# Second attention of a gated two-layer block: other orders within a group, and key blocks written by ScalarE

### Which function is being tuned?

```python
x = x + tanh(g_xattn[0]) * L0_xattn(layernorm(x), ctx)      # 16 heads of 128
x = x + tanh(g_ffn[0]) * L0_ffn(layernorm(x))               # 64 experts, 8 per token, and a shared one
x = x + tanh(g_xattn[1]) * L1_xattn(layernorm(x), ctx)      # 16 heads of 16
x = x + tanh(g_ffn[1]) * L1_ffn(layernorm(x))               # 8 experts, 2 per token, and a shared one

# routing of L0_ffn
scores = sigmoid(x @ router_weight.T); sc = scores + e_bias
group_scores = top_k(sc.reshape(n, 8, 8), 2).sum(-1)
topk_idx = top_k(where(in the best 4 groups, sc, 0), 8)

# L1_xattn: the first 48 context rows (main) and the last 16 (dca) have softmaxes of their own
q = ln(x @ Wq + bq, qn_w, qn_b)                             # ln over the 16 values of a head
k = ln(y_main @ Wk + bk, kn_w, kn_b);  v = y_main @ Wv + bv
k_dca, v_dca = the same of y_dca, with kn_dca_w, kn_dca_b
ctx = softmax(q k.T / 4) v + softmax(q k_dca.T / 4) v_dca
out = ctx @ Wo + bo
```

### What was edited?

The three parts are these.

- In a group of the second attention, VectorE takes the third softmax front and the second back ahead of the next group's projections, and norms all of them later; TensorE transposes the first tile of weights ahead of the projections, and the other orders follow. `k1T` and GpSimd's work on it go: ScalarE writes `k_blocks` straight from the bank in 16 activations, with scale and bias columns that are already masked by head (`key_cols`). GpSimd makes the mask before the routed experts.
- In the prologue the first keys are projected, normalized and written before the first tokens are; VectorE's waits for the last scatter there go.
- The routing's temporaries move from `soft` to `acc_rows`, and the first attention's last two residuals move into the first turn of the routing.

```diff
-        sigs = soft[:, 3, 512:1024].rearrange("p (b n) -> p b n", b=2)
-        keys2 = soft[:, 2, 0:512].rearrange("p (j h e) -> p j h e", j=G, h=2)
-        part = [soft[:, n // 4, (n % 4) * 256:(n % 4 + 1) * 256] for n in range(16)]
...
         rows = ExitStack()
         xw = sb("xw", [P, 2, G, ROW], scope=rows)
         acc_rows = sb("acc_rows", [P, 2, NA, G, DIM], scope=rows)
+        route_t = acc_rows[:].rearrange("p b n j d -> p (b n) (j d)")
+        sigs = route_t[:, 3, 512:1024].rearrange("p (b n) -> p b n", b=2)
+        keys2 = route_t[:, 2, 0:512].rearrange("p (j h e) -> p j h e", j=G, h=2)
+        part = [route_t[:, n // 4, (n % 4) * 256:(n % 4 + 1) * 256] for n in range(16)]
...
-            def key_blocks(i):
-
-                pool.wait_ge(t_ring.free, T4 + TA * i + (TF - 2 if i is first_group else 2))
-                for b in range(2):
-                    for c in range(C):
-                        pool.tensor_tensor(
-                            k_blocks[:, b, c], k1T[:, c, b * SKV:(b + 1) * SKV].unsqueeze(1).to_broadcast([P, 8, SKV]),
-                            head_mask[:].unsqueeze(2).to_broadcast([P, 8, SKV]), ALU.mult).then_inc(k_blocks_ready, 1)
-
-            for n in range(NA):
-                pool.wait_ge(acc_added[n], 16 * 4 * NQ)
+            for e in ("pe", "act", "dve"):
+                pool.wait_ge(done1[e], 1)
             pool.memset(head_mask[:], 1.0).then_inc(mask_step, 1)
...
             pool.memset(ctx1T[:], 0.0).then_inc(mask_step, 1)
-            key_blocks(0)
-            with pool.Fori(1, NG - 1) as i:
-                key_blocks(i)
-            key_blocks(NG - 1)
+            pool.wait_ge(table_stored, 16 * (NG + 1))
+            pool.wait_ge(zeroed, 16 * NA)
...
+            experts(NQ - 1, True)
...
-            residual(NG - 1, G - 2, one_bank=True)
-            residual(NG - 1, G - 1, one_bank=True)
-            dve.wait_ge(o_read, 2 + NT)
             dve.drain().then_inc(done1["dve"], 1)
...
             dve.wait_ge(r_loaded, 64)
             dve.wait_ge(zeroed, 16 * NA)
-            for e in done1.values():
-                dve.wait_ge(e, 1)
             ROUTE_CHAIN = NORMED_CHAIN + 24 + 2 * G
             ROUTE_BASE = PREP_CHAIN + STEP_CHAIN * NG - KEY_CHAIN
                 ch.at(ROUTE_BASE + ROUTE_CHAIN * i)
-                dve.wait_ge(t_ring.free, T2 + TRF + TR * i)
+                dve.wait_ge(t_ring.free, T2 - T_HEADS + TRF if i is first_group else T2 + TRF + TR * i)
                 if not last:
                     normed(i + 1, EPS0)
+                if i is first_group:
+                    residual(NG - 1, G - 2, one_bank=True)
                 dve.wait_ge(table_stored, 16 * (i + 1))
                 sig, sc, eq, oth, msk, rep, t0, t1, sel = [sigs[:, i % 2, :]] + part[1:8] + part[0:1]
...
                 dve.scalar_tensor_tensor(out=xw[:, i % 2, :, DIM:ROW], in0=tiles(t0), scalar=2.5,
                                          in1=sums.unsqueeze(2).to_broadcast([P, G, E0]), op0=ALU.mult,
                                          op1=ALU.mult).then_inc(rows_ready, 1)
+                if i is first_group:
+                    residual(NG - 1, G - 1, one_bank=True)
+                    dve.wait_ge(o_read, 2 + NT)
                 for j in range(G):
                     residual(NG + i, j, i, 2)
                 if not last:
...
                         qr.read(dve)[:].rearrange("p (j n) -> p j n", j=2),
                         bq1[:].unsqueeze(1).to_broadcast([P, 2, DIM]), ALU.add).then_inc(q_ring.free, 1)
-            def deviation(i):
-                dve.wait_ge(q1_squared, i + 1)
-                ch.add(dve.tensor_reduce(qk1_stat[:, 0, :], qk1_sq[:], AX.X, ALU.add))
-                ch.wait()
-                ch.add(dve.tensor_scalar(qk1_stat[:, 0, :], qk1_stat[:, 0, :], 1.0 / D1, EPS1, ALU.mult, ALU.add))
-                ch.wait()
-                inverse_root(qk1_stat[:, 1, :], qk1_stat[:, 0, :], QK)
+            def deviation(squared, lo=0, hi=QK):
+                dve.wait_ge(q1_squared, squared)
+                v = qk1_stat[:, 0, lo:hi]
+                ch.add(dve.tensor_reduce(v, qk1_sq[:, lo:hi, :], AX.X, ALU.add))
+                ch.wait()
+                ch.add(dve.tensor_scalar(v, v, 1.0 / D1, EPS1, ALU.mult, ALU.add))
+                ch.wait()
+                inverse_root(qk1_stat[:, 1, lo:hi], v, hi - lo)
             def scale(lo, hi, ready):
...
                 soft2_front(i, 0)
                 soft2_front(i, 1)
                 soft2_back(i, 0)
+                soft2_front(i, 2)
+                soft2_back(i, 1)
                 if not last:
                     project_keys((i + 1) % 2)
-                soft2_front(i, 2)
-                if not last:
-                    project_queries()
-                soft2_back(i, 1)
-                if last:
+                else:
                     split_weights(0)
                 soft2_front(i, 3)
                 soft2_back(i, 2)
-                attention_out(i, 0)
-                if not last:
-                    deviation(i + 1)
-                    scale_keys()
+                if not last:
+                    project_queries()
                 else:
                     split_xn(0)
                     split_weights(1)
                 soft2_back(i, 3)
                 if not last:
+                    deviation(i + 3)
+                attention_out(i, 0)
+                if not last:
                     scale_queries()
+                    scale_keys()
                 else:
                     split_weights(2)
                 attention_out(i, 1)
-                if last:
+                if not last:
+                    row_stats(norm)
+                    row_roots(EPS0)
+                else:
                     split_weights(3)
+                attention_out(i, 2)
+                if not last:
+                    row_apply(norm)
+                else:
                     split_weights(4)
-                else:
-                    row_stats(norm)
-                if not last:
-                    row_roots(EPS0)
-                attention_out(i, 2)
-                if not last:
-                    row_apply(norm)
                 attention_out(i, 3)
                 assert last or ch.k == ATT_CHAIN, ch.k
             ATT_BASE = ROUTE_BASE + ROUTE_CHAIN * NG - NORMED_CHAIN + 1
             ATT_CHAIN = FRONT_CHAIN + 5 * G
             ch.at(ATT_BASE - 1)
-            for n in range(NA):
-                dve.wait_ge(acc_added[n], 16 * 4 * NQ)
             dve.wait_ge(w3_loaded, 16 * W3)
+            dve.wait_ge(mask_step, 3)
+            for n in range(4):
+                dve.tensor_scalar(key_cols[:, n, :], head_mask[:], norm_cols[:, 2 + n:3 + n], None,
+                                  ALU.mult).then_inc(cols_ready, 1)
             ch.add(dve.memset(v_blocks[:], 0.0))
             ch.wait()
             qr.at(Q4)
                                              in1=xi, op0=ALU.mult, op1=ALU.add).then_inc(acc_used, 1)
             project_keys(0)
+            deviation(1, G * H1, QK)
+            scale_keys()
             add_up(0)
             dve.wait_ge(acc_used, NA)
             normed(0, EPS0)
             add_up(1)
             project_queries()
-            deviation(0)
-            scale_keys()
+            deviation(2, 0, G * H1)
             scale_queries()
             dve.wait_ge(acc_used, 2 * NA)
             normed(1, EPS0)
             for i in range(2, NG):
                 add_up(i)
             dve.wait_ge(acc_used, NA * NG)
-            assert ch.k == 1 + FRONT_CHAIN + NORMED_CHAIN
+            assert ch.k == 1 + FRONT_CHAIN + NORMED_CHAIN + KEYS_CHAIN
+            ATT_BASE += KEYS_CHAIN
             with dve.Fori(0, NG - 2) as i:
                 attention(i, i + 2, False)
...
                     act.activation(dst[:, 0:2, lo:hi], src[:, :, lo:hi], ACT.Copy)
                     ins = act.activation(dst[:, 2, lo:hi], src[:, 0, lo:hi], ACT.Copy)
                 ins.then_inc(t_ring.free, 1)
+                if not alone:
+                    tokens1_in()
+
+            def tokens1_in():
                 for c in range(C):
                     act.activation(xnT[:, c, :], tr.read(act)[:], ACT.Copy).then_inc(t_ring.free, 1)
-            def squares(i):
-                act.wait_ge(q_ring.free, Q4 + QA * (i + 1))
-                act.activation(qk1_sq[:], qk1[:], ACT.Square).then_inc(q1_squared, 1)
+            def squares(i, lo=0, hi=QK):
+                act.wait_ge(q_ring.free, Q4 + QA * i + (QA if lo == 0 else 2))
+                act.activation(qk1_sq[:, lo:hi, :], qk1[:, lo:hi, :], ACT.Square).then_inc(q1_squared, 1)
             def keys1_in():
-                src = tr.read(act)[:, 0:C * P].rearrange("p (n k) -> p n k", k=SKV)
-                dst = k1T[:].rearrange("p c (b k) -> p (c b) k", b=2)
-                for n, (lo, hi) in enumerate(((0, MAIN), (MAIN, SKV))):
```

(127 more changed lines are left out.)

### Where does the old version spend its time?

The page is one execution under the profiler, slowest core; times in us unless marked ns, Lnnn a source line. Parts: engine busy times, 40 slices in busy tenths (PEclk is TensorE's granted clock), DMA queues, the critical chain, the costliest instruction groups (busy, mean ns, idle before and its releaser), DMA issues. The chain is left out here.

```text
span 1274.8 us, 16545 instructions
## 1 busy us (share of the span) xinstructions
PE 959.2 (75%) x5499; PEld 797.2 (63%) x5499; DVE 725.5 (57%) x1684; ACT 434.6 (34%) x810; POOL 284.5 (22%) x225
## 2 busy tenths in 40 slices
PE   5989989989976530567676446676586899999998
PEld 3867867858755420456565323343454899999898
DVE  7266667586576889322223259767866644444443
ACT  4564455364542310111111004344253332322331
POOL 0423304214100000578888701101100000000000
PEclk9998999999987665787878768778677899989999
DMA  8004000000000032488878561000000000000000
GB/s 279 4 1 142 2 1 1 1 1 1 1 1 21 21 97 60 114 176 171 179 168 180 82 247 60 1 3 1 0 1 1 1 1 18 1 17 0 16 1 17
DMA packets 58944, 66.47 MB, mean 52 GB/s; under 512 B 5069, under 2 KB 55687, under 8 KB 58119
## 3 DMA queue, kind: packets, MB, share of 16 engines
q1 hardware_dynamic: 45236, 46.45, 11.5%
q0 software_dynamic: 12288, 18.88, 8.4%
q10 hardware_dynamic: 1363, 0.37, 0.1%
HBM read 48.13 MB, written 17.56 MB: 52 GB/s over the span
## 5 line engine op out<-in xcount | busy, mean ns | idle before, releaser
L2016 PE MATMUL bank<-gu_hi,xnT_split 128*128 128x352 f32 x640 | 163.8, 329 | 4.0 <-DVE soft L1224 4.0
L485 POOL TENSOR_TENSOR q_lo<-soft,q_hi 128x512 fp32r<-128x512 f32 x64 | 93.2, 1457 | 237.8 <-ACT soft L1362 237.7
L2016 PEld LDWEIGHTS bank<-gu_hi,xnT_split 128*128 128x128 f32 x640 | 114.0, 191 | 4.9 <-DVE soft L1224 4.6
L496 POOL DMA_INDIRECT xg<-table,src_now x64 | 64.0, 1000 | 203.9 <-DVE src_now L951 184.7
L506 POOL DMA_INDIRECT acc<-y,dst_now x64 | 102.3, 1599 | 26.0 <-issue 19.6
L2016 PE MATMUL bank<-gu_lo,xnT_split 128*128 128x352 f32 x320 | 104.1, 325 | 0.0
L1224 DVE SCALAR_TENSOR_TENSOR soft<-sg,combine_w,bank 128x176 f32<-128x176 f32 x160 | 56.3, 394 | 69.9 <-PE bank L2016 64.3
L724 DVE COPY qT<-bank 128x512 f32<-128x512 f32 x64 | 44.2, 690 | 89.5 <-PE bank L1723 88.4
L971 DVE TENSOR_SCALAR y<-bank,xg 128x256 f32<-128x256 f32 x64 | 28.0, 479 | 102.2 <-PE bank L1843 96.8
L1567 ACT ACTIVATE sg<-bank 128x352 f32<-128x352 f32 x80 | 37.1, 465 | 126.2 <-PE bank L2016 120.4
L1830 PEld LDWEIGHTS bank<-xgT,w_gu 128*88 128x88 f32 x512 | 72.9, 187 | 6.7 <-issue 4.4
(11 more groups left out here) (273 smaller groups left out, 2251.8 us busy)
## 6 DMA issues: line engine op xcount, KB each, us to landing
w_gu<-in_L_ffn_w_gu SPq DMA_DIRECT2D x32, 352.0 KB
w_dn<-in_L_ffn_w_down SPq DMA_DIRECT2D x32, 176.0 KB
acc<-zeros SPq DMA_DIRECT2D x2, 2176.0 KB, 11.2
acc_rows<-acc SPq DMA_DIRECT2D x8, 512.0 KB, 4.9
gu<-in_L_gu SPq DMA_DIRECT2D x1, 3520.0 KB, 13.9
table<-xw SPq DMA_DIRECT2D x4, 640.0 KB
wo<-in_L_xattn_Wo SPq DMA_DIRECT2D x2, 1024.0 KB, 15.3
wq<-in_L_xattn_Wq SPq DMA_DIRECT2D x1, 2048.0 KB, 17.7
```

The costliest lines, as they stand in the source:

```text
L485: pool.tensor_tensor(q2_lo[:, h % 3, :], q2[h % 2], q2_hi[:, h % 3, :], ALU.subtract).then_inc(q2_split, 1)
L496: pool.indirect_dma_start(xg[:, q, e, :], None, table, bass.IndirectOffsetOnAxis(ap=src_now[:, q, e:e + 1], axis=0)).then_inc(xg_loaded[q] ...
L2016: mm = pe.matmul(b[:, 0:2 * F1], v[:, c, j * P:(j + 1) * P], w[:, c, p, o, :], start=(n == 0), stop=(n == len(terms) - 1))
```

### What were the times without the change?

| what | us |
|---|---|
| median of 3 runs (1275.23 to 1278.02) | 1276.44 |
| the profiled execution | 1276.61 |
| its span | 1274.8 |
| first attention's end: VectorE's norm of group 1, ahead of the first routing, begins at | 392.90 |
| second attention, scores of groups 0, 1, 2, 3 begin at | 770.81, 824.98, 879.33, 934.21 |
| the two activations of `keys1_in` in the prologue, together | 0.81 |
| VectorE busy in 825 to 879 (54 us) | 38.59 |
| TensorE busy in 825 to 879 | 37.13, at a granted clock of 0.75 |
| TensorE busy in 985 to 1275 (290 us) | 272.51, at a granted clock of 0.97 |

### Faster or slower?

Faster: a run takes 2.2% less time than it did.

The changed kernel took 1247.92 us (median of 4, 1246.79 to 1249.15) against 1275.97 us of the kernel before on the same chip: a ratio of 0.9778, 95% interval 0.9761 to 0.9795, so 2.2% faster, 28 us. The forecast was 1236 us.

What follows compares the result with a forecast made beforehand. No engine was full; VectorE's order and the chain from the last softmax to the next group's scores set the end. Routing 11 + prologue 7 + turns 25 = 43, taken as 40 off: 1236 us, between 1222 and 1253.

Steps and rivals of the forecast that it cites:

- VectorE waits for the first attention's last outputs, and the routing can begin 11 us sooner.: First routing: VectorE's norm fills its wait for the last two residuals, so routing starts at about 387, 11 us off.
- The early keys are worth 7 us in the prologue.: Second attention's prologue: with keys ready early, GpSimd's blocks and adding up no longer delay the first maximum; estimated 7 us.
- The other half of this step: Prologue: GpSimd's later adding up no longer pushes the first maximum to 779.18; part of the estimated 7 us.
- VectorE's idle time of 4.4 us ahead of the sums goes with the new orders.: Second attention's loop: VectorE no longer stands ahead of the second sum, removing 4.4 us of idle before the sums.
- A turn of the loop falls from 54 to about 46 us, 25 us in all.: Second attention's loop: three turns of 54.2, 54.3 and 54.9 us fall to about 46, 8 us each, 25 in all.
- The term for the 16 activations, 5 to 7 us: Loop turn, counted against the gain: 16 activations between key transposes and scores take 5 to 7 us instead of 0.81.
- The last group gains nothing.: Last group of the second attention, after the three turns: no gain was counted.
- The strongest way to the other side, turns of 60 us.: Loop: activations and later queries lengthen turns to 60 us, 18 more, eating routing and prologue: 1278 us; slower given 0.03.
- 3 us off for new waits, 43 to 40.: Whole kernel: some of the summed 43 us gain turns into new waits, so 40 us was taken.

### Why was the prediction right in direction and 12 us too low?

The kernel got faster, 1275.97 to 1247.92 us, inside the range of 1222 to 1253 and 12 us above the forecast of 1236. **The main cause is the new orders in the loop of the second attention**: with GpSimd writing the key blocks they take 25.0 us off (1261.64 to 1236.67), with ScalarE writing them 31.5 (1279.45 to 1247.92). The orders of the three engines were moved together, so which of the moved pieces gives how much is not shown. The routing, begun ahead of the first attention's last two residuals, and the early keys of the prologue together take 14.3 us off (with the loop as before, its orders and GpSimd's blocks, the kernel took 1261.64 us). Of these the routing is 9.1 us (with the two residuals back ahead of it the changed kernel took 1256.98 us), which leaves some 5 us for the early keys, which no run took out alone. Against these stands ScalarE's write of the blocks at the place where the change puts it, 11.3 us (1236.67 to 1247.92). 14.3 + 25.0 - 11.3 is 28.0, what was measured. It is the place that costs: with the last tile's context copy moved into the middle of the 16 activations, ScalarE's write took the kernel to 1234.34 us, no longer than with GpSimd's (1236.67).

- *VectorE waits for the first attention's last outputs, and the routing can begin 11 us sooner.* Right: it began 11.06 us sooner. 2 us were given back at the end of the first routing turn, where VectorE waits for the shared expert's product because TensorE only then comes from the attention's tail. Putting the two residuals back cost 9.1 us.
- *The early keys are worth 7 us in the prologue.* Right in kind, somewhat too large: from the experts' first gather to the first scores it took 252.3 us before, 249.1 in the changed kernel's profile and 246.9 to 247.3 in four further runs with the same code there, 3 to 5 us less. The scores of group 0 no longer wait for the blocks, but for the queries. The other half of this step, that the adding up no longer holds the first maximum, gave 0.4 us: the maximum comes 8.0 us after the scores begin, for 8.4 before.
- *VectorE's idle time of 4.4 us ahead of the sums goes with the new orders.* Wrong: 3.4 us of it stayed, as it stands ahead of the first sum, which waits for the exponential. The gain came from another place: the wait of 4.62 us for the first tile's output and the norms of the next group, which stood ahead of the last sum. From the scores to the last division a turn took 44.4 us before and 32.9 after; from there to the next scores 9.9 and 18.0.
- *A turn of the loop falls from 54 to about 46 us, 25 us in all.* This is the step that failed most: the turns took 50.8, 50.9 and 49.2 us and gave 12.5. The term for the 16 activations, 5 to 7 us, was right: they took 5.68. The term that was left out is what waits behind them: ScalarE copies the last tile's context only after the blocks, and TensorE does that tile's output (3.2 us) before the scores. The copy moved into the middle of the blocks took turns to 47.6, 45.8 and 45.0 us and the kernel to 1234.34. With GpSimd writing the blocks the turns took 46.7, 46.1 and 46.2 us. That these come to the forecast 46 is in part luck, as the idle time that it counted on hardly went.
- *The granted clock*, which the forecast did not price: in the changed kernel the scores of groups 1 to 3 took 8.8 to 10.3 us, after TensorE's wait for the copy, and 7.42 us before; with the copy in time they took 7.42 us in two turns of three. The windows view (window, length, then busy us and instructions of TensorE, its weight loads, VectorE, ScalarE, GpSimd, then TensorE's clock, the DMA share and GB/s) of the scores of group 1 in the kernel before:

```profile
824.91:832.40 7.49, 7.49 (x20) 2.83 (x20) 6.74 (x14) 4.21 (x8) 0.00 (x0) 1.00 0.00 1
```

and in the changed kernel:

```profile
809.28:819.60 10.32, 10.32 (x19) 4.06 (x19) 5.63 (x9) 4.18 (x8) 0.00 (x0) 0.71 0.00 0
```

- *The last group gains nothing.* Wrong: it gained 3.7 us although its scores took 9.7 us instead of 7.4. Softmax pieces that stood behind other work moved ahead there too, but no run shows that this is the reason.
- *The strongest way to the other side, turns of 60 us.* It did not come with the new orders. With the old ones and ScalarE's blocks, turns reached 55.8 to 59.5 us and the kernel 1279.45 us, no faster than before. Its own sum, 18 us more in the turns against 18 us off in routing and prologue, gives 1276 and not the 1278 us that stand there.
- *3 us off for new waits, 43 to 40.* Too little: the three turns gave 12.5 us less than forecast and routing, prologue and mixture together 6.7 us less. That the last group gave 3.7 us which nobody forecast is luck; the profiles are 27.5 us apart.

The Trainium skill, "ScalarE: Activation LUTs", section "Rules for kernel authors", budgets about 0.3 us for an activation and 0.83 ns for each element; an estimate from it for eight of 192 and eight of 64 elements is 6.5 us. The trace has 5.68 us for the 16, less than this estimate, and that is what counts here.

### What carries over to other kernels?

An engine that takes over work puts that work ahead of everything later in its program, so besides the duration price the next small instruction behind it that another engine waits for. Here half a microsecond of copy behind 5.7 us of activations cost 13.6 us in three turns (1247.92 us, and 1234.34 with the copy in the middle of the activations). When two changes meet in one loop, time them apart and together: the orders were worth 25 us, and the write at its place took 11 of them away.

### What did the runs show of the hardware?

A short wait of TensorE cost more than its length. After 2.94 us of idle time, waiting for the context copy, four matmuls of 256 columns took 2.07 us, and 1.13 us where the copy came in time; the granted clock over a group's scores was 0.71 in the changed kernel and 1.00 before (1.00 is 2.4 GHz; at the lower level, 1.2 GHz, it is 0.50). Moving one copy so gave back 13.6 us in three turns, where 3.5 us had passed from the end of the blocks to the scores (856.72 to 860.20); the scores of the three groups alone went from 28.8 to 24.0 us.

GpSimd and VectorE slow each other down. With GpSimd writing blocks, VectorE's instructions on four elements of each partition took 0.96 us, about one of GpSimd's four products (4.04 us for the four), and 0.16 otherwise; in the kernel before, scaling the queries took 2.06 us beside GpSimd and 1.22 us without it, and GpSimd's four products 5.97 us there and 4.04 us beside smaller work. The timeline of all engines in the kernel before:

```profile
867.23 5.97 POOL L536 TENSOR_TENSOR k_blocks<-k1T,head_mask 128x512 f32<-128x512 f32 x4 [48.20 <-ACT k1T L1458]
869.24 2.06 DVE L1032 TENSOR_TENSOR qk<-qk,qk_stat 128x1024 f32<-128x1024 f32 x1
```

The Trainium skill, "GPSIMD Engine Reference", section "Specifications", says that GpSimd's way to the on-chip memory is shared with VectorE, with contention where an instruction of VectorE reads two inputs from there or runs in a mode with two ports. The trace agrees for the scaling and the short products, which have two such inputs. In the kernel before, two integer instructions on four elements with one input took 0.96 and 0.97 us beside GpSimd and 0.17 otherwise; that they ran in such a mode no run here shows.
